# Decayed linear attention with two logarithms for the gates, masks by pairs, and the LayerNorm a step later

## What was changed

ScalarE takes the logarithm of `1 + e` for both gates in one instruction of twice the width, GpSimd adds the two, and the sum goes to the scan; VectorE no longer forms `1 + e_lam` and the product. The scan's second operand, formerly a tile of 76.0 for a running minimum, is a stretch of zeros in PSUM that is added; the clamp moves into the centring. One mask and one copy take the scores of a sequence's two heads, instead of one for each head. PSUM banks are dealt out anew, and the zeros lie in a bank that also takes scores. Within a step the order changes on all engines; the transposes of `u_sb` come one step later, output projection, residual and statistics one step later, and the normalised `x1` one step later, so that the attention has one step more in which to drain.

```diff
+        e_gates = sb("e_gates", [P, 2, GW])
+        e_lam, e_gam = e_gates[:, 0, :], e_gates[:, 1, :]
+        log_gates = sb("log_gates", [P, 2, GW])
...
-        ps_k, ps_q, ps_v = ps[:, 0, :], ps[:, 1, :], ps[:, 2, :]
+        ps_k, ps_q, ps_v = ps[:, 0, :], ps[:, 1, :], ps[:, 7, :]
         ps_ss = ps_q
-        ps_u = [ps[:, 3, 0:3 * P], ps[:, 4, 0:3 * P]]
-        ps_y = ps[:, 3, :]
-        ps_o = ps[:, 4, :]
-        ps_a = [ps[:, b, 0:3 * P] for b in (5, 6, 7, 2)]
+        ps_u = [ps[:, 2, 0:3 * P], ps[:, 3, 0:3 * P]]
+        ps_y = ps[:, 2, :]
+        ps_o = ps[:, 3, :]
+        ps_a = ps[:, 4:8, 0:3 * P]
+        ps_zero = ps[:, 6, 3 * P:4 * P]
...
@@ -240,8 +242,9 @@
             step(GROUPS + 1, 1, GROUPS // 2)
+            step(GROUPS + 2, 0, GROUPS // 2 + 1)
             step2(1, 1, 0)
-            step(GROUPS + 2, 0, GROUPS // 2 + 1)
+            step(GROUPS + 3, 1, GROUPS // 2 + 1)
             ffn_steps(eng, step2, 2)
...
-                              q_sb[rows, p, s * T + P:(s + 1) * T], start=True, stop=True).then_inc(S["scored"], 1)
+                    mm = pe.matmul(ps_a[:, n, 2 * P:3 * P], v_sb[rows, p, s * T + P:(s + 1) * T],
+                                   q_sb[rows, p, s * T + P:(s + 1) * T], start=True, stop=True)
+                mm.then_inc(S[("scored0", "scored1")[s]], 1)
...
+                if live(j, 3):
+                    g = j - 3
+                    if isinstance(j, int) and j == 3:
+                        pe.wait_ge(S["loaded_wo"], 16)
+                    after(pe, "y_done", g + 1)
+                    for t in range(GT):
+                        mm = pe.matmul(ps_o[:, t * P:(t + 1) * P], yT[:, o, t * P:(t + 1) * P], wo[:, :],
+                                       start=True, stop=True, skip_group_check=True)
+                    mm.then_inc(S["o_proj"], 1)
...
                 if live(j, 2):
-
+                    g = j - 2
+                    after(pe, "u_moved", g + 1)
+                    for s in range(SEQ):
+
+                        after(pe, ("y_done", "res_done")[s], g)
+                        for b in range(3):
+                            mm = pe.transpose(ps_u[s][:, b * P:(b + 1) * P], u_sb[:, p, s, b, :], ident)
+                        mm.then_inc(S["u_turned"], 1)
...
-            def cross(g, p, units):
-                for n in units:
-                    after(act, "masked", 4 * g + n + 1)
-                    nc.scalar.copy(a_sb[:, p, n, 1, :], ps_a[n][:, P:2 * P]).then_inc(S["crossed"], 1)
+            def cross(g, p, s):
+
+                after(act, ("masked0", "masked1")[s], g + 1)
+                after(act, "y_summed", g - 1)
+                nc.scalar.copy(a_sb[:, p, H * s:H * s + H, 1, :],
+                               ps_a[:, H * s:H * s + H, P:2 * P]).then_inc(S[("crossed0", "crossed1")[s]], 1)
...
                 if live(j, 1):
                     g = j - 1
-                    after(act, "k_normed", g + 1)
-                    after(act, "plus_one", g)
-                    nc.scalar.activation(e_lam[:, :], cols(kn, o), ACT.Exp, scale=gates[:, 0:1],
-                                         bias=gates[:, 1:2]).then_inc(S["lam_exp"], 1)
-                    after(act, "inv_done", g)
-                    nc.scalar.activation(e_gam[:, :], cols(kn, o), ACT.Exp, scale=neg_gates[:, 2:3],
-                                         bias=neg_gates[:, 3:4]).then_inc(S["gam_exp"], 1)
+                    after(act, "gates_exp", g + 1)
+                    after(act, "log_summed", g)
+                    nc.scalar.activation(log_gates[:, :, :], e_gates[:, :, :], ACT.Ln,
+                                         bias=ones[:, 0:1]).then_inc(S["gates_logged"], 1)
...
                 if live(j, 1):
-                    after(act, "inv_done", g + 1)
-                    after(act, "cum_done", g)
-                    nc.scalar.activation(log_inv[:, :], inv_rho[:, :], ACT.Ln, bias=zero[:, 0:1]).then_inc(S["inv_logged"], 1)
...
-                    after(act, "inv_logged", g + 1)
+                    cross(g, o, 1)
+                    after(act, "log_summed", g + 1)
                     after(act, "written", g)
                     nc.scalar.activation(rho[:, :], log_inv[:, :], ACT.Exp, scale=-1.0,
                                          bias=zero[:, 0:1]).then_inc(S["rho_done"], 1)
...
+                if live(j, 0):
+                    g = j
+                    after(act, "k_normed", g + 1)
+                    nc.scalar.activation(e_lam, cols(kn, p), ACT.Exp, scale=gates[:, 0:1], bias=gates[:, 1:2])
...
                 if live(j, 0):
                     g = j
...
-                if live(j, 1):
-                    cross(j - 1, o, (2, 3))
...
-            def mask(g, p, units):
-                for n in units:
-                    after(dve, "scored", 4 * g + n + 1)
-                    pair = ps_a[n].rearrange("p (b t) -> p b t", b=3)[:, 0:3:2, :]
-                    v.tensor_tensor(a_sb[:, p, n, 0:3:2, :], pair, causal.unsqueeze(1).to_broadcast([P, 2, P]),
-                                    ALU.mult).then_inc(S["masked"], 1)
+            def mask(g, p, s):
+
+                after(dve, ("scored0", "scored1")[s], g + 1)
+                after(dve, "y_summed", g - 1)
+                pair = ps_a[:, H * s:H * s + H, :].rearrange("p n (b t) -> p n b t", b=3)[:, :, 0:3:2, :]
+                v.tensor_tensor(a_sb[:, p, H * s:H * s + H, 0:3:2, :], pair,
+                                causal.unsqueeze(1).unsqueeze(1).to_broadcast([P, H, 2, P]),
+                                ALU.mult).then_inc(S[("masked0", "masked1")[s]], 1)
...
+                if live(j, 3):
+                    g = j - 3
+                    if isinstance(j, int) and j == 3:
+                        dve.wait_ge(S["loaded_xtok"], 16)
+                    after(dve, "o_proj", g + 1)
+                    v.tensor_tensor(res[:, o].rearrange("p t d -> p (t d)"),
+                                    x[:, bass.ts(g, GT), :].rearrange("p t d -> p (t d)"), ps_o,
+                                    ALU.add).then_inc(S["res_done"], 1)
...
                 if live(j, 1):
                     g = j - 1
-                    after(dve, "lam_exp", g + 1)
-                    v.tensor_scalar(one_plus[:, :], e_lam[:, :], 1.0, None, ALU.add).then_inc(S["plus_one"], 1)
-                    after(dve, "plus_one", g + 1)
-                    after(dve, "gam_exp", g + 1)
-                    after(dve, "inv_logged", g)
-                    v.scalar_tensor_tensor(out=inv_rho[:, :], in0=e_gam[:, :], scalar=1.0, in1=one_plus[:, :],
-                                           op0=ALU.add, op1=ALU.mult).then_inc(S["inv_done"], 1)
+                    after(dve, "marked", g)
+                    after(dve, "log_summed", g + 1)
+                    after(dve, "scored1", g + 1)
+                    for t in range(GT):
+
+                        tile = slice(t * P, (t + 1) * P)
+                        last = v.tensor_tensor_scan(cum[:, tile], log_inv[:, tile], ps_zero, 0.0, ALU.add, ALU.add)
+                    last.then_inc(S["cum_done"], 1)
+                    mask(g, o, 1)
+                    after(dve, "cum_done", g + 1)
+                    c3 = cum[:, :].rearrange("p (t k) -> p t k", k=P)
+                    v.tensor_scalar(mid[:, :], c3[:, :, MID], CUM_MAX, None, ALU.min).then_inc(S["mid_done"], 1)
+                    after(dve, "cum_done", g + 1)
...
+                if live(j, 4):
+                    g = j - 4
+                    after(dve, "rstd_done", g + 1)
+                    for t in range(GT):
+                        st = v.tensor_scalar(x1[:, bass.ds(GT * g + t, 1), :].rearrange("p t d -> p (t d)"), res[:, p, t, :],
+                                             mv[:, p, t, 0:1], rstd[:, p, t:t + 1], ALU.subtract, ALU.mult)
+                    st.then_inc(S["x1_done"], 1)
+                if live(j, 1):
+                    g = j - 1
+                    after(dve, "fall_done", g)
+                    after(dve, "mid_done", g + 1)
+                    c3 = cum[:, :].rearrange("p (t k) -> p t k", k=P)
+                    x3 = cent[:, :].rearrange("p (t k) -> p t k", k=P)
+                    v.scalar_tensor_tensor(out=x3, in0=c3, scalar=CUM_MAX, in1=mid[:, :].unsqueeze(2).to_broadcast([P, GT, P]),
+                                           op0=ALU.min, op1=ALU.subtract).then_inc(S["centred"], 1)
...
-                    after(dve, "inv_logged", g + 1)
-                    for t in range(GT):
-
-                        tile = slice(t * P, (t + 1) * P)
-                        last = v.tensor_tensor_scan(cum[:, tile], log_inv[:, tile], cum_max[:, :], 0.0,
-                                                    ALU.add, ALU.min)
-                    last.then_inc(S["cum_done"], 1)
...
-                    v.tensor_tensor(x3, c3, c3[:, :, MID:MID + 1].to_broadcast([P, GT, P]),
-                                    ALU.subtract).then_inc(S["centred"], 1)
...
+                    g = j - 1
```

(188 more changed lines are left out.)

66 lines of the change are left out of this document (27 added, 39 removed).

## What the kernel has to compute

```python
k = k / jnp.maximum(jnp.linalg.norm(k, axis=-1, keepdims=True), 1e-12)
gamma = jax.nn.sigmoid(Wg * k + bg)
lam = jax.nn.sigmoid(Wl * k + bl)
rho = (1.0 - lam) * gamma
def step(S, inp):
    q_t, k_t, v_t, r_t = inp
    rho_col = r_t[:, :, None, :]
    outer = v_t[:, :, :, None] * k_t[:, :, None, :]
    S = rho_col * S + (1.0 - rho_col) * outer
    y_t = jnp.einsum('bhv,bhvk->bhk', q_t, S)
    return (S, y_t)
...
x = _layernorm(x + attention(x))
h = silu(fp4_linear(x, w_gate)) * fp4_linear(x, w_up)
x = _layernorm(x + fp4_linear(h, w_down))
```

## Baseline

| what | value |
|---|---|
| time, median of 3 runs (lowest, highest) | 230.85 us (230.75, 234.76) |
| the profiled execution: its own time, its span | 232.32 us, 230.5 us |
| busy over the span: PE, DVE, ACT, POOL | 174.6, 186.4, 161.1, 111.0 us |
| busy in the stretch 65 to 80 us (attention): PE, DVE, ACT, POOL | 13.02, 14.14, 11.15, 3.43 of 15 us |
| busy in the stretch 135 to 230 us (feed-forward): PE, DVE, ACT, POOL | 76.58, 77.06, 82.29, 69.35 of 95 us |
| mean granted TensorE clock, as a share of full speed | 0.942 |
| the chain that ended last: DVE, PE, issue, ACT, POOL | 45%, 21%, 15%, 13%, 1% |

### One profiled run, no edit

How to read it: one execution, slowest core, us unless ns; L and a number is a source line. 1 busy time by engine, 2 the same in 40 slices (tenths; PEclk the granted TensorE clock), 3 DMA queues, 4 the chain that set the end, 5 groups by cost and what they waited for, 6 DMA issues and landing times.

```text
span 230.5 us, 3864 instructions
## 1 busy us (share of the span) xinstructions
PE 174.6 (76%) x1019; PEld 121.7 (53%) x1019; DVE 186.4 (81%) x485; ACT 161.1 (70%) x366; POOL 111.0 (48%) x144
## 2 busy tenths in 40 slices
PE   0787967779798988747728878999898989887750
PEld 0133544545464746436504456777676777666640
DVE  1088897988898989888569999999999999999100
ACT  2245848566678786476243568899999999988772
POOL 0022506463324151415120366888888888859941
PEclk9997999958999999979976799999999999999997
DMA  6993000000000000000000000000000000000111
GB/s 178 310 306 108 0 0 4 1 0 0 0 3 1 0 0 0 0 0 4 0 0 0 1 1 3 0 23 23 26 23 23 23 23 23 23 24 24 41 34 53
DMA packets 7332, 7.52 MB, mean 33 GB/s; under 512 B 592, under 2 KB 5904, under 8 KB 7184
## 3 DMA queue, kind: packets, MB, share of 16 engines
q1 hardware_dynamic: 7312, 7.29, 10.4%
HBM read 5.20 MB, written 2.10 MB: 32 GB/s over the span
## 4 chain that ended last, share of the span: by engine, by line
DVE 45%; PE 21%; issue 15%; ACT 13%; DMA 2%; POOL 1%; DVEq 1%; SPq 1%; ACTq 0%; POOLq 0%
DVE ps L922 5%; DVE ps L909 5%; DVE cum L777 3%; PE ps L396 3%; ACT ss_log L576 2%; DVE x_norm L903 2%; PE ps L381 2%; DVE ps L869 2%; DVE ps L924 2%; DVE a_sb L747 2%; DVE block_inv L907 2%; PE ps L452 2%; PE ps L358 2%; DVE x_sum L913 2%; PE ps L388 2%
## 5 line engine op out<-in xcount | busy, mean ns | idle before, releaser
L1051 POOL TENSOR_TENSOR h_round<-h_magic,h_sum 128x704 f32<-128x704 f32 x16 | 26.9, 1678 | 6.9 <-DVE h_sum L891 6.7
L995 POOL TENSOR_TENSOR u_sb<-wr,grow 128x256 f32<-128x256 f32 x16 | 11.3, 726 | 38.4 <-DVE wr L794 30.7
L452 PE MATMUL ps<-wdT,hqT 128*128 128x130 f32 (+1 forms) x192 | 27.1, 276 | 2.0 <-ACT hqT L639 2.0
L452 PEld LDWEIGHTS ps<-wdT,hqT 128*128 128x128 f32 (+1 forms) x192 | 25.0, 190 | 5.4 <-ACT hqT L639 2.6
L479 PE MATMUL ps<-wgT,xqT 128*128 128x352 f32 x64 | 24.0, 500 | 1.4 <-ACT xqT L626 1.4
L483 PE MATMUL ps<-wuT,xqT 128*128 128x352 f32 x64 | 23.4, 491 | 0.7 <-DVE h_sum L891 0.7
L1029 POOL TENSOR_TENSOR b_q<-x_round,block_scale 128x256 f32<-128x256 f32 x16 | 10.1, 628 | 25.6 <-DVE x_round L916 25.6
L1035 POOL TENSOR_TENSOR b_q<-h_round,block_scale 128x704 f32<-128x704 f32 x16 | 22.2, 1385 | 0.2
L443 PE MATMUL ps<-consts,b_q 128*128 128x128 f32 (+1 forms) x96 | 13.9, 281 | 9.9 <-POOL b_q L1035 8.1
L343 PE MATMUL ps<-q_sb,v_sb 64*128 64x256 f32 x64 | 12.5, 459 | 9.7 <-DVE v_sb L763 9.7
L396 PE MATMUL ps<-xT,wqkv 128*128 128x512 f32 (+1 forms) x16 | 10.9, 769 | 9.9 <-ACT ss_log L576 9.9
(11 more groups left out here) (137 smaller groups left out, 519.2 us busy)
## 6 DMA issues: line engine op xcount, KB each, us to landing
out<-y_out SPq DMA_DIRECT2D x16, 128.0 KB, 1.8
xT<-x_by_feature SPq DMA_DIRECT2D x1, 1536.0 KB, 8.9
xT<-x_by_feature SPq DMA_DIRECT2D x2, 256.0 KB, 3.5
wqkv<-w_qkv SPq DMA_DIRECT2D x1, 192.0 KB, 2.5
consts<-const SPq DMA_DIRECT2D x1, 192.0 KB, 4.1
w_raw<-w_down SPq DMA_DIRECT2D x1, 176.0 KB, 3.9
w_raw<-w_gate SPq DMA_DIRECT2D x1, 128.0 KB, 3.3
w_raw<-w_up SPq DMA_DIRECT2D x1, 128.0 KB, 3.2
```

Of the source, the lines that this page charges most:

```text
L452: pe.matmul(ps_dn[:, t, :], hqT[0:rows, o, t, c, :], wdT[0:rows, c, :], start=(c == 0), stop=False, skip_group_check=True)
L1051: gp.tensor_tensor(h_round[:, :], h_magic[:, :, :].rearrange("p t f -> p (t f)"), h_sum[:, :, :].rearrange("p t f -> p (t f)"), ALU.subtra ...
```

## Expected

VectorE was taken to bound the attention steps: 0.95 us less a step, some 7.5 us over eight, plus 2 to 3 us from one_plus, less about 2 us of draining, gave 8 us less: 222.8 us, range 216.5 to 230.5.

## Measured

Change in run time: +2.4%.

The changed kernel takes 237.33 us (median of 4 runs, 235.92 to 239.31) against 231.03 us: a ratio of 1.0235, 95% interval 1.0132 to 1.0339. The change made it slower, by some 6 us; whether by more than 2%, the interval leaves open. 8 us less had been forecast. The profiled execution took 239.31 us, the longest of the four, with a span of 237.5 us.

A forecast was written before the change was run, and what follows sets the result against it.

The forecast's parts named there:

- VectorE bounds the attention steps: Attention steps: VectorE sets their length; without the one_plus add and inv_rho multiply its work falls from some 10.2 to 9.1 us.
- GpSimd's sum costs 0.7 us: Between gates and scan: adding the two logarithms on GpSimd, estimated at half of the 1.41 us of two products.
- The loop from k through the logarithm, the sum and the scan back to k: Attention step: normalised k, two exponentials, logarithm, sum, scan, centring, next k; about 9.7 us, 0.95 us less a step.
- The stretched one_plus: Attention steps: removing the add that averaged 975 ns against 420 undisturbed saves 2 to 3 us more in all.
- One step more of draining: End of attention: output projection and LayerNorm come a step later, at a cost of about 2 us.
- The feed-forward stage stays: Feed-forward stage, from about 120 us on: no change in its time.
- The other side: Attention steps: GpSimd's sum queues, every scan waits, steps stretch about 1.2 us, draining adds two: 242 us; slower given 0.10.

## Looking back

### Why the prediction was wrong

The prediction was 222.8 us, faster with a chance of 0.67; the kernel became slower, 237.33 us. The main cause is the place of the new sum in GpSimd's queue. VectorE waited 21.5 us for it over eight scans. With GpSimd's order alone changed, so that the sum stands first, the kernel took 223.21 us, about 5% less than the kernel before (ratio 0.9482; 234.26 us in the median beside it).

- *VectorE bounds the attention steps, and the change takes 1.1 us a step off it.* The work fell by rather more: in a steady step VectorE was busy 9.89 us before and 8.53 after. But as VectorE was freed the bound passed to a ring of waits through GpSimd: a steady step lasts 10.88 us instead of 10.65, with 2.35 us of VectorE's idle time in it.
- *GpSimd's sum costs 0.7 us, half of what two products take.* Mis-sized by a misread row: the two products that take 1.41 us together are 256 elements wide each, as much as the sum of 512. The sum measured 1.27 us. The Trainium skill, page "GPSIMD Engine Reference", section "3.1 Elementwise — side-by-side cycle accounting", has about 2.6 cycles for each element of such an operation with two inputs and some time for dispatch; by its 1.2 GHz that would be an estimate of 1.1 us and the dispatch. The trace agrees, with 1.27 us.
- *The loop from k through the logarithm, the sum and the scan back to k takes 9.7 us.* This is the step that failed. The count let the sum start when its logarithms were ready, and left out what GpSimd has to do before: products 1.42 and 0.63 us, add 0.20, power 1.02. These products take wr, which VectorE forms, as `(rho - 1)` times k, after the scan and the centring of the group before. So the ring runs from wr through products, add, power, sum and scan to the next wr, and it takes 10.88 us. With add and power alone moved behind the sum the steady step was 9.62 us, and the time 230.35 us. That 9.62 lies near the 9.7 of the count is luck: with the sum first, it still starts when the products are done (75.44 us), 0.3 us after its logarithms, so the ring is another one than was counted. VectorE's new order has a part in it as well, which the count left out: wr starts 5.15 us after its scan, 2.27 before the change. What an earlier wr would give wasn't tried.
- *The stretched one_plus gives back 2 to 3 us in the first steps.* It is gone (it had taken 2.86 us beside one weight operation, 0.42 in the median), but the weight rounding now holds up the sums themselves: the first scan comes at 21.64 us against 19.06, with the logarithms ready at 17.78. With the weight rounding alone moved behind the sum the time was 229.85 us. These late scans also leave TensorE idle (4.11 us before 24.04), and its granted clock is 0.66 between 20 and 30 us (0.86 before the change); with the sum first it is 1.00 from 15 to 80 us. What the clock alone cost wasn't measured apart.
- *One step more of draining costs about 2 us.* From the last scan to the first product of the feed-forward stage it takes 22.42 us against 18.52, 3.9 us more, and 22.70 with the sum first: the order of GpSimd's queue has no part in that. Two other things show in the rows. By VectorE's new order wr starts 4.55 us after the last scan instead of 2.26, and what hangs on it comes as much later. And TensorE runs slower there: the six transposes of `u_sb` take 1.54 us against 0.87, at a granted clock of 0.66 in the first 10.7 us of the stretch against 0.84 in the first 9.3 before. With the sum on VectorE the transposes took 0.87 us again and the stretch 20.89 us, 2.4 more than before; so about 2.4 us look like VectorE's order, and the other 1.5 like the clock. The draining wasn't tried by itself.
- *The feed-forward stage stays.* From that product on 112.79 us against 110.26, with a granted clock of 0.67 in the first 20 us of it against 0.79; with the sum first, 110.07 and 0.80. The profiled execution was the longest of the four, so its 2.5 us aren't all in the median.
- *The other side: the sum queues behind the weight work and the products.* That was the mechanism, put at 242 us and given a chance of 0.10. Its size was too large for the steady step (0.23 us over the old one, not 1.2), but the chance was far too small: the queue's order stood in the diff, and the two rows that price it (products 1.41 us, power 1.01 us) in the trace of before.

Put together, for the profiled executions: the first scan 2.6 us later, the seven steps between the first and the last scan 2.0 us shorter where some 9 had been expected (seven times 0.95, and the 2 to 3), draining 3.9 us longer, the rest 2.5 us longer; 7.0 us in all. Against the kernel before, then, the loss lies in the later start, the draining and what follows; the sum's place behind the other operations of its queue took away the gain that would have paid for them. With the sum first the seven steps took 69.1 us instead of 82.7, more than the expected gain.

### What to carry to other kernels

An operation that is moved to an engine with idle time joins that engine's queue at one place, and it waits for all that stands in front, whatever the engine's share of busy time (GpSimd was busy 51% of the span); follow the ring through that queue, in program order, before the gain is counted. Put what the bound engine waits for first in the queue, and fill the engine's known waits (here 6.3 us before the products) with work that nobody waits for. When a price is taken from a row with a count behind it, compare the elements of all its instructions together.

### What was not expected of the hardware

The zeros in PSUM seem to do something, though the scan's length by itself (1.35 us against 1.36) doesn't show it. Before, with both operands in SBUF, a group's scans took 2.39 us beside a weight operation of GpSimd; timeline of the kernel before:

```profile
40.05 2.99 POOL L1018 TENSOR_TENSOR w_raw<-w_t,w_c 128x1152 f32<-128x1152 f32 x1
...
41.88 2.39 DVE L777 TENSOR_TENSOR_SCAN cum<-log_inv,cum_max 128x128 f32<-128x128 f32 x4
```

With the second operand in PSUM and the sum first in the queue, the scans lie beside the same operation and keep their length, while the centring, with both operands in SBUF, takes 2.47 us beside the next one (0.68 otherwise):

```profile
37.08 2.64 POOL L1030 TENSOR_TENSOR w_raw<-w_t,w_c 128x1152 f32<-128x1152 f32 x1
37.32 1.35 DVE L800 TENSOR_TENSOR_SCAN cum<-log_inv,ps 128x128 f32<-128x128 f32 x4 [0.63 <-POOL log_inv L1015]
...
39.80 2.15 POOL L1033 TENSOR_TENSOR w_q<-w_raw,w_scale 128x1152 f32<-128x1152 f32 x1
...
40.02 2.47 DVE L827 SCALAR_TENSOR_TENSOR cent<-cum,mid 128x512 f32<-128x512 f32 x1
```

The Trainium skill, page "SBUF — State Buffer", section "Who interferes with whom", says that an instruction of VectorE with two inputs in SBUF contends with a GpSimd instruction that reads SBUF, and that one with at most one SBUF input does not, outside the modes that use two ports. These rows agree. That exception matters: one_plus, with a single input, took 2.86 us beside a weight operation in the kernel before (0.42 in the median); whether it ran in such a mode no row here shows. No kernel was run with the zeros in SBUF and the rest as after, so the part of PSUM in this is likely, not shown.
